# The end of one cross attention and the opening of the next, put into the list of pieces between them

### Which function is being tuned?

```python
# x: (4, 128, 128), ctx_1024: (4, 2048, 128), 16 heads of 8
x = x + L0_xattn(ctx_1024, ctx_1024, layernorm(x), ...)          # softmax over 2048 keys
x = x + L0_attn(layernorm(x), ...)                               # h = layernorm; qkv; unit q, k; softmax over 128; x + out
x = x + L0_ffn(layernorm(x), ...)                                # two layers: windowed attention, then a gelu MLP
x = x + L1_xattn(ctx_1024, ctx_1024, layernorm(x), mask, ...)    # softmax over 2048 keys, masked
x = x + L1_attn(layernorm(x), ...)
x = x + L1_ffn(layernorm(x), ...)
```

### Which lines change?

The lists of the middle now also hold the end of the first cross attention (`o_`: sums, turn, projection and residual, a pair at a time) and the opening of the second (`c_`: norm, query, split, stack, the nine chunks of maxima, the first max rows, a pair at a time). Pair 0's `o_` pieces and its first self-attention pieces are issued beside the steps of n = 3, by the table `BESIDE`; pair 1's `c_` pieces are issued beside the steps of n = 4. Pair 1's `o_` pieces and pair 0's `c_` pieces stand in the middle's lists. The lists have a new order, in which pair 0 goes ahead of pair 1. The weights of the second windowed layer get another place and are loaded during n = 2; the table that stacks the queries is built in the middle; eight clock-keeping matmuls become four.

```diff
-KEEP = {"start": 2, "middle": 8, "spins": 8, "experts": 26}
+KEEP = {"start": 2, "middle": 4, "spins": 8, "experts": 26}
...
+MIDDLE_PE = """
+    o_turn_sums:01@7 a_turn_qk:00@4 o_turn:01@7 a_turn_qk:01@0 a_scores:01@2 o_out:01@6 a_scores:00@4 a_scores:02@0
+    a_scores:03@2 a_weigh:00@6 a_weigh:01@7 a_turn_sums:00@6 a_turn_sums:01@7 a_turn_out:00@6 a_turn:01@7 a_out:00@6
...
+    f_turn_qk:12@2 f_scores:13@0 c_turn:00@7 c_query:00@7 f_scores:12@2 c_stack:00@6 c_stack:01@7 c_max:00@4 f_turn_p:13@0
+    c_max:01@4 c_max:02@0 f_weigh:13@7 f_turn_p:12@2 f_out:13@6 f_weigh:12@7 c_max:03@4 f_out:12@6 g_shift:11@7 c_max:04@0
+    c_stack:02@6 c_max:05@4 c_max:06@0 g_turn:11@7 c_max:07@2 g_last:11@7 g_wide:11@4 c_stack:03@6 c_max:08@2 g_down:11@6
+    c_row:00@7
+"""
...
+BESIDE = {
+    "PE": {(3, 1): "o_turn:00", (3, 3): "o_out:00", (3, 19): "a_turn:00", (3, 23): "a_qkv:00", (3, 26): "a_qkv:01",
+           (4, 5): "c_turn:01", (4, 6): "c_query:01", (4, 9): "c_stack:04", (4, 11): "c_stack:05", (4, 13): "c_stack:06",
+           (4, 14): "c_stack:07"},
+    "ACT": {(3, 1): "o_rows:00", (3, 19): "a_rows:00", (3, 24): "a_square:00", (3, 27): "a_square:01",
+            (4, 5): "c_rows:01", (4, 9): "c_take:04", (4, 11): "c_take:05", (4, 13): "c_take:06", (4, 14): "c_take:07"},
+    "DVE": {(3, 3): "o_add:00", (3, 11): "a_stats:00", (3, 17): "a_apply:00 a_once:00", (3, 23): "a_bias:00",
+            (3, 26): "a_bias:01", (3, 28): "a_length:00", (3, 30): "a_length:01",
+            (4, 1): "c_stats:01", (4, 3): "c_apply:01", (4, 6): "c_split:01"},
+}
+
+POOL_FIRST, POOL_NEXT, POOL_LAST, POOL_AFTER = "a_rstd:00", "a_res:00 a_values:00 a_values:01", "c_rstd:01", "c_qexp:02 c_qexp:03"
...
-        order = [("Q", 1, 0), ("X", B, 0), ("Q", 1, 1), ("X", B, 1), ("Q", 1, 2), ("Q", 1, 3)]
-        order += [("X", B, 2), ("Q", 1, 4), ("Q", 1, 5), ("X", B, 3), ("Q", 1, 6), ("Q", 1, 7)]
-        return order + [("X", B, m) for m in range(4, MAXES_FIRST[1])] + [("R", B, 0)]
+        return []
...
+        def pe_middle0(pe, keep_clock, free_banks, turn_sums, max_chunk, max_rows):
...
+            def o_turn_sums(l, g):
+                free("o_turn_sums", l, g)
+                turn_sums(B - 1)
+
+            def o_turn(l, g):
+                bank = free("o_turn", l, g)
+                pe.wait_ge(sem("attended"), 2 * (g + 1))
+                turn(attn_tok, g, bank).then_inc(signal("o_turn", l, g), 1)
+
+            def o_out(l, g):
+                bank = free("o_out", l, g)
+                pe.wait_ge(*done("o_rows", l, g))
+                for b in pair(g):
+                    last = pe.matmul(ps[:, bank, b % 2 * P:(b % 2 + 1) * P], xnT[:, b, :], wx[0]["o"][:, :], start=True, stop=True)
+                last.then_inc(signal("o_out", l, g), 1)
+
+            def c_turn(l, g):
+                bank = free("c_turn", l, g)
+                pe.wait_ge(*done("c_apply", l, g))
+                turn(xn, g, bank).then_inc(signal("c_turn", l, g), 1)
+
+            def c_query(l, g):
+                bank = free("c_query", l, g)
+                pe.wait_ge(*done("c_rows", l, g))
+                pe.wait_ge(sem("w_q1"), loads["w_q1"])
+                pe.matmul(ps[:, bank, 0:2 * P], wx[1]["q"][:, :], flat(xnT[:, both(g), :]), start=True, stop=True)\
+                  .then_inc(signal("c_query", l, g), 1)
+
+            def c_stack(l, i):
+                g, j = i // QUADS, i % QUADS
+                bank = free("c_stack", l, i)
+                pe.wait_ge(*done("c_split", l, g))
+                pe.wait_ge(*done("c_pick", l, 0))
+                for p in range(2):
+                    for part in range(3):
+                        last = pe.matmul(ps[:, bank, p * 2 * P:(p + 1) * 2 * P], pick_later[part][:, 2 * j + p, :],
+                                         q_part[part][:, g * 2 * P:(g + 1) * 2 * P], start=(part == 0), stop=(part == 2))
+                last.then_inc(signal("c_stack", l, i), 1)
+
+            def c_max(l, m):
+                free("c_max", l, m)
+                max_chunk(B, m, 1)
+                max_chunk(B, m, 0)
+
+            def c_row(l, i):
+                free("c_row", l, i)
+                max_rows(B, i)
...
+            def between():
+
+                pe.wait_ge(sem("max_taken"), STEPS * B)
+                pe.wait_ge(sem("e_taken"), 2 * STEPS * B)
+                pe.wait_ge(sem("v_ready"), 4 * (B + 1))
+                pe.wait_ge(sem("k_evacuated"), 4 * (B + 1))
+                pe.wait_ge(sem("max_rows_ready"), 4 * B)
+                pe.wait_ge(*done("a_bias", 0, 1))
+                pe.wait_ge(*done("a_rows", 0, 0))
+                keep_clock(0, KEEP["middle"])
+                for kind, l, i in MIDDLE["PE"]:
+                    work[kind](l, i)
+                for kind, l, i in MID_LAST:
+                    pe.wait_ge(*done(RELEASED_BY[kind], l, i))
...
+            def c_take(l, i):
+                g, j = i // QUADS, i % QUADS
+                act.wait_ge(*done("c_stack", l, i))
+                act.activation(q_max[:, 2 * j:2 * j + 2, both(g), :],
+                               ps[:, MID_BANK["c_stack", l, i], :].rearrange("p (j b q) -> p j b q", j=2, b=2), ACT.Identity,
+                               bias=special[:, 0:1]).then_inc(signal("c_take", l, i), 1)
...
+            def o_add(l, g):
+                dve.wait_ge(*done("o_out", l, g))
+                dve.wait_ge(sem("x_biased"), 1)
+                dve.tensor_tensor(x[:, both(g), :], xn2[:, both(g), :], two("o_out", l, g), ALU.add).then_inc(signal("o_add", l, g), 1)
+
+            def c_stats(l, g):
+                dve.wait_ge(*done("end", 1, g))
+                mean_and_var(x, g)
+                dve.tensor_scalar(veps[:, both(g)], meanvar[:, both(g), 1], 1e-5, None, ALU.add).then_inc(signal("c_stats", l, g), 1)
+
+            def c_apply(l, g):
+                dve.wait_ge(*done("c_rstd", l, g))
+                normal(xn, x, rstd, g).then_inc(signal("c_apply", l, g), 1)
+
+            def c_split(l, g):
+                dve.wait_ge(*done("c_query", l, g))
+                dve.wait_ge(sem("w_q1"), loads["w_q1"])
+                cols = slice(g * 2 * P, (g + 1) * 2 * P)
+                src, parts = ps[:, MID_BANK["c_query", l, g], 0:2 * P], [t[:, cols] for t in q_part]
+                rests = [t[:, cols] for t in q_rest]
+                dve.tensor_scalar(rests[0], src, bx[1]["q"][:, :], None, ALU.add)
+                link(dve.tensor_scalar(parts[0], src, bx[1]["q"][:, :], None, ALU.add))
+                dve.tensor_tensor(rests[1], rests[0], parts[0], ALU.subtract)
+                link(dve.tensor_tensor(parts[1], rests[0], parts[0], ALU.subtract))
+                dve.tensor_tensor(parts[2], rests[1], parts[1], ALU.subtract).then_inc(signal("c_split", l, g), 1)
+
+            def c_taken(l, m):
+                take_max(B, m)
...
+            def c_pick(l, i):
+                pool.wait_ge(sem("k_stored"), keys_stored(B + 1))
+                for part in range(3):
+                    words = pick_later[part].rearrange("p j r -> p (j r)").bitcast(U32)
+                    alone(pool.memset(words, 0), "picks_later", part + 1)
+                picks_of(pool.tensor_copy, pick_later, PART_Q).then_inc(signal("c_pick", l, i), 1)
...
+            def c_qexp(l, i):
+                g, quads = i // 2, ((0, 1), (1, QUADS))[i % 2]
+                for j in range(*quads):
+                    pool.wait_ge(*done("c_take", l, QUADS * g + j))
+                words = q_both[:, :, :, :, :].rearrange("p i j b q -> p (i j b q)").bitcast(U32)
+                words = words.rearrange("p (i j b q) -> p i j b q", i=2, j=PAIRS, b=B)
+                part = words[:, :, 2 * quads[0]:2 * quads[1], both(g), :]
+                pool.tensor_copy(part[:, 1, :, :, :], part[:, 0, :, :, :]).then_inc(signal("c_qexp", l, i), 1)
...
             def gated_weights():
 
                 sp.wait_ge(sem("e_psum"), 2 * STEPS * B)
-                for l in range(2):
-                    load(wqkvf[:, l, :], a["L0_ffn_wqkv"][l], "w_f0")
-                    load(wof[:, l, :, :], a["L0_ffn_wo"][l].rearrange("(t p) n -> p t n", p=P), "w_f0")
+                local_weights(0)
...
+                if n == B - 2:
+                    sp.wait_ge(sem("t_psum"), 4 * B)
+                    local_weights(1)
...
+                for kind, l, i in beside("PE", n, k):
+                    pieces[kind](l, i)
...
-                else:
-                    norm_turned(1)
-                    project_queries(1)
...
-                turn_sums(n0 + B - 1)
-                project_out(l)
+                if l:
+                    turn_sums(n0 + B - 1)
+                    project_out(l)
 
             pe.wait_ge(sem("w_base"), loads["w_base"])
             pe.wait_ge(sem("consts_ready"), 2)
+            pieces, between = pe_middle0(pe, keep_clock, free_banks, turn_sums, max_chunk, max_rows)
             keep_clock(0, KEEP["start"])
             cross_attention(0)
```

(213 more changed lines are left out.)

169 lines of the change are left out of this document (89 added, 80 removed).

### What did one profiled run look like?

One profiled execution on the slowest core, in us unless ns is written; L12 is line 12 of the kernel. 1 busy time (PEld: TensorE's weight loads), 2 busy tenths in 40 slices (PEclk: granted clock), 3 DMA queues, 4 the chain that ended last, 5 costly groups with the idle time before them and its releaser, 6 DMA issues. The chain is left out here.

```text
span 739.8 us, 20563 instructions
## 1 busy us (share of the span) xinstructions
PE 625.2 (85%) x8618; PEld 412.3 (56%) x8621; DVE 495.6 (67%) x780; ACT 463.1 (63%) x928; POOL 168.4 (23%) x205
## 2 busy tenths in 40 slices
PE   6979989969989958867786756898998998976997
PEld 3356667546666627536644631566665765644665
DVE  6667788858898351295668646889888999423432
ACT  4756787956977925456467323689697798912321
POOL 4271701600702520061133301052070000000000
PEclk9989999979999976897999987799999999978999
DMA  5556664255635440000000015014423305000000
GB/s 141 155 165 239 176 249 148 77 143 201 213 120 164 130 157 1 2 0 1 1 1 1 1 21 164 6 60 140 141 76 117 113 15 182 4 1 0 1 1 15
DMA packets 33239, 65.49 MB, mean 89 GB/s; under 512 B 11610, under 2 KB 19972, under 8 KB 31732
## 3 DMA queue, kind: packets, MB, share of 16 engines
q1 hardware_dynamic: 33148, 64.18, 27.6%
HBM read 42.18 MB, written 21.25 MB: 86 GB/s over the span
## 5 line engine op out<-in xcount | busy, mean ns | idle before, releaser
L2010 DVE TENSOR_REDUCE max_part<-ps 128x2 f32<-128x1024 f32 x256 | 300.4, 1218 | 59.5 <-PE ps L1619 58.5
L1876 ACT ACTIVATE probs<-ps 128x512 f32<-128x512 f32 x512 | 274.8, 595 | 81.7 <-PE ps L1677 77.4
L1698 PE MATMUL ps<-probs,vones 128*9 128x128 f32 x4096 | 167.0, 279 | 15.0 <-ACT sums L1817 9.3
L1619 PE MATMUL ps<-kstack,q_both 52*128 52x512 bf16 x512 | 158.5, 396 | 11.7 <-DVE max_part L2010 9.0
L1677 PE MATMUL ps<-q_both,kstack 52*128 52x128 bf16 x2048 | 160.3, 222 | 0.4 <-ACT q_both L1817 0.4
L1698 PEld LDWEIGHTS ps<-probs,vones 128*9 128x9 f32 x4096 | 90.2, 91 | 60.3 <-ACT probs L1876 31.5
L1677 PEld LDWEIGHTS ps<-q_both,kstack 52*128 52x128 bf16 x2048 | 109.8, 95 | 9.6 <-issue 4.7
L1619 PEld LDWEIGHTS ps<-kstack,q_both 52*128 52x128 bf16 x512 | 46.9, 95 | 73.7 <-issue 38.7
L2128 POOL CAST k_part<-k_rest 128x512 bf16<-128x512 f32 x28 | 17.1, 610 | 195.8 <-ACT k_rest L1857 194.7
L1599 PE MATMUL ps<-wx_v,ctxT 128*128 128x128 f32 x256 | 38.0, 293 | 4.2 <-DVE vones L1984 2.4
L1587 PE MATMUL ps<-ctxT,wx_k 128*128 128x512 f32 x64 | 36.0, 649 | 1.4 <-ACT q_both L1817 1.4
(11 more groups left out here) (238 smaller groups left out, 825.3 us busy)
## 6 DMA issues: line engine op xcount, KB each, us to landing
kstack<-k_twice SPq DMA_DIRECT2D x124, 128.0 KB, 2.7
k_twice<-k_part SPq DMA_DIRECT2D x16, 512.0 KB, 5.9
k_once<-k_part SPq DMA_DIRECT2D x16, 512.0 KB, 6.2
kstack<-k_once SPq DMA_DIRECT2D x124, 64.0 KB, 2.6
ctx_dram<-ctxT SPq DMA_DIRECT2D x4, 1024.0 KB, 6.1
ctxT<-ctx_dram SPq DMA_DIRECT2D x4, 1024.0 KB, 5.2
ctx_in<-in_ctx SPq DMA_DIRECT2D x3, 1024.0 KB, 5.5
q_both<-in_L_ffn_wqkv SPq DMA_DIRECT2D x2, 768.0 KB
```

The source lines that it names most:

```text
L1619: last = pe.matmul(ps[:, BANK_OF["X", n, m][e], :], q_max[head_rows(e, ROWS), p, n % B, :], kstack[head_rows(e, ROWS), n % 2, p, c * BANK: ...
L1698: last = pe.matmul(ps[32 * i:32 * i + VW, ACC, j * P:(j + 1) * P], vones[:, n % 2, t, 4 * j + i, :], probs[:, s % SLOTS, e, 2 * u + p, :], ...
L1876: act.activation(probs[:, s % SLOTS, e, :, :], ps[:, bank_of(("E", s, e)), :].rearrange("p (t q) -> p t q", t=4), ACT.Exp, scale=HD ** -0. ...
L2010: dve.tensor_reduce(max_part[:, m // CHUNKS % 2, m % CHUNKS, :], ps[:, lo:lo + 2, :], AX.X, ALU.max)\
```

### How long did it take before?

| what | value |
|---|---|
| three runs | 737.5, 743.88, 744.1 us (median 743.88) |
| the profiled execution | 741.57 us, span 739.8 us |
| TensorE matmul busy | 625.2 us, 85% |
| VectorE busy | 495.6 us, 67% |
| ScalarE busy | 463.1 us, 63% |
| GpSimd busy | 168.4 us, 23% |
| mean granted TensorE clock | 0.931 of full speed |

### What happened to the run time?

The edit saved 2.6% of the run time.

The changed kernel takes 721.11 us (median of four runs, 716.78 to 725.31), the kernel before 743.99 us in runs beside it. The ratio is 0.974, with a 95% interval of 0.9687 to 0.9794 (the two medians alone give 0.969): faster. The profiled executions have spans of 723.5 and 739.8 us, 16.3 us apart; the profiled execution of the changed kernel was the longest of its four runs (725.31 us), so the profiles show less of the gain than the medians do.

A forecast was written before the change was run, and what follows sets the result against it. Where the change acts, no engine was taken to be full; chains of small dependent works set the time. The terms -28 - 5 + 6 + 7 gave -20 us, so 722 us, between 706 and 736.

The forecast's parts named there:

- the opening of the second cross attention left the path: Second opening, norm's statistics to first step scores: pair 0 passes it inside the middle, taking about 28 us off the path.
- The start of the middle (-5 us): TensorE idles from 275 to 280 us; pair 0 arrives with norm and first products done, saving 5 us.
- the opening's pieces in the middle (+6 us): Pair 0's opening needs VectorE about 14 us, TensorE some 10; the middle has room, but ordered lists cost 6 us.
- The pieces beside the steps of n = 3 (+3 us): Pieces beside the steps of n = 3 are paid nearly in full, TensorE and VectorE being busy there: 3 us.
- The pieces beside the steps of n = 4 (+4 us): Pieces beside the steps of n = 4 are paid nearly in full, TensorE and VectorE being busy there: about 4 us.
- The way to the other side: Pair 1 waits behind pair 0's pieces in the lists; middle grows some 40 us, time about 752 us; slower: 0.05.

### Why was the prediction right, and which of its terms were not?

**The total.** Forecast were 722 us, which is the profiled 741.57 us less 20; measured were 721.11 us against 743.99, -22.9 us. The main mechanism was right. That the number came out so close is partly luck: the forecast's five terms (-28, -5, +6, +3 and +4 us), as the two profiles measure them, add up to -13.1 us and not to -20.

**The main cause: the opening of the second cross attention left the path.** The prediction took 28 us for it. In the trace the stretch from the middle's last addition to the first scores of the steps went from 28.5 to 0.2 us. (That the engines mostly wait there was read from 5 of these us; over all of them TensorE was busy 14.69 and VectorE 16.89 us.) With pair 0's opening put back behind the middle, and all else of the change kept, the stretch is 24.3 us and the kernel takes 746.27 us, no faster than before (ratio 1.0052, 1.0014 to 1.0091). So the whole gain hangs on this overlap; without it the other parts of the change together bring nothing. The Trainium skill says on its page "Perfetto Trace Analysis", section "Optimization Strategy", that a kernel with several regimes, between which the most contended engine changes, may gain by interleaving them. This case agrees: in the old opening VectorE was the busiest engine, with 16.89 of 28.5 us, in the middle ahead of it TensorE, with 130.63 of 175.4 us.

**The start of the middle (-5 us) and the opening's pieces in the middle (+6 us).** Together they were forecast as +1 us, and the middle went from 175.4 to 174.5 us, so the sum is right, but neither size is. The reason given, that pair 1 starts where it did and its chain ends the middle, holds: from the start of the middle (the end of the first cross attention's last weighted product) pair 1's self attention ended after 50.9 us (52.3 before), and the middle's end followed 123.6 us later (123.1 before). So the start gave 1.4 us and not 5. The opening's pieces, which lie behind that point, cost nothing that these profiles show, although they are 14.3 us of work for VectorE and 7.1 us for TensorE: with the opening put back behind the middle, the same stretch took 124.2 us without them. The sum left out what the new order costs without the lead of pair 0, that is, without its first pieces beside n = 3. With these pieces put at the front of the middle, pair 1's self attention ended only after 66.6 us and the middle took 190.2 us, 15.7 us more than in the changed kernel and 14.8 us more than before. Whether the order in which pair 0 goes ahead of pair 1 costs this, or the place that the moved pieces got in that run, was not tried.

**The pieces beside the steps of n = 3 (+3 us).** This term was too small by a factor of about three: n = 3 took 61.7 us, against 51.6 before (10.1 us less) and 53.1 with no pieces beside it (8.6 us less). The 8.6 us are the fairer figure: in the first quarter of n = 3 (cut into four at the splits of its maxima) the granted clock was 0.87 with the pieces and without them, and 1.00 in the kernel before. The 3 us of the forecast are about what the pieces occupy TensorE at full clock (51.40 us of n = 3 with pair 0's norms moved, 48.40 before). It passed over what a step does: VectorE serves the two pairs of banks that hold the maxima, and four norm operations of 2.85 us together in one step made TensorE wait 2.08 us. Behind the wait the granted clock fell, to a mean of 0.95 in the third quarter of n = 3, where it was 1.00 before. With the norms moved behind the last maximum of sequence 3, and the turn that follows them moved too, this quarter went from 15.5 to 12.8 us (12.6 before), the fourth from 16.8 to 15.9 us, and n = 3 to 57.0 us. What stays is 3.9 to 5.4 us, most of it in the last quarter (15.9 us, 12.9 before). There ScalarE is busy 13.97 us instead of 12.01 and TensorE 14.85 instead of 12.72, so it goes with the pieces' own work; that is read from busy times and was not tested.

**The pieces beside the steps of n = 4 (+4 us).** The second cross attention's steps went from 174.5 to 180.5 us; with pair 1's opening left out they took 174.9 us. So 5.6 to 6.0 us: the kind of cost was right, the size short by a third.

**The way to the other side.** That the new lists make pair 1 wait and the middle grow by 40 us did not happen in the changed kernel. It shows in small where pair 0 has no lead: pair 1's self attention then ended 14.3 us later than before, and the middle was 14.8 us longer.

**What is not explained by the change.** The terms of the two profiles give -28.3 - 0.9 + 10.1 + 6.0 = -13.1 us. A further 3.1 us come from ahead of n = 3, where the order of the work is the same. Nearly all of it lies where the first cross attention goes over to sequence 2 (29.7 us from the last split of maxima of sequence 1 to the second of sequence 2 before, 26.9 in the changed kernel, 25.2 to 27.2 in the four other profiles with this order of work). With one profile of the kernel before, it stays open whether the change has a part in that. The profiles differ by 16.3 us, the medians by 22.9. The 6.6 us between come from which execution was profiled: the changed kernel's was 4.2 us above its median, that of the kernel before 2.4 us below. Executions do scatter by that much: one and the same middle took 168.5, 171.0 and 174.5 us, at mean granted clocks of 0.93, 0.91 and 0.88.

### What carries over to other kernels?

Look for a serial stretch between two stages in which no engine is busy much more than half of the time, and for a part of the data that finishes the stage ahead early: its opening can hide there, here nearly for free. A lead of one half over the other paid as well in this case: 15.7 us in the middle for 8.6 us in the steps. Price work put into a steady loop by the resource that the loop hands round (here the banks that VectorE frees), not by its busy time alone: 2.85 us of VectorE in one step cost TensorE 2.08 us at once and a slower clock behind it. The same work four steps later, after the last hand-over, left that quarter near its old length and did not lengthen the next.

### What did the runs show of the hardware?

A wait of 2.08 us in a stretch where TensorE was otherwise busy was followed by products at about half the speed: two products of the same shape took 1.12 us ahead of it and 2.08 us behind it, that is the lower of the two levels, 1.2 instead of 2.4 GHz. In the three runs with this order of the norms the third quarter of n = 3 had a granted clock of 0.95, 0.97 and 0.95; with the wait gone it had 1.00. The Trainium skill, page "TensorE: Matmul & The Clock Gate", Part 1 ("The HAM clock gate"), lists these two states of the clock and says that it is set by how busy the engine has been recently; the two durations agree with the two states.

When pair 0's opening stood alone behind the middle, all its 24.3 us ran at a granted clock of 0.50, with TensorE busy for 12.56 of them. That stretch was slow twice over: by its waits, and by the clock at which its products then ran. In the kernel before, the opening of all four sequences ran at a mean granted clock of 0.74: 0.50 from 440 to 450 us, where TensorE was busy for 5.53 us, and 0.91 from 450 to 455 us, where stacking and maxima kept it busy throughout.
